# One gathered field of every fourth tile loaded row by row by SP, with a re-planned prologue, in a recommendation-model kernel

## What was changed

Three fields' worth of gathers leave GpSimd: the field 21 (`SP_FIELD`) of tiles 5, 9 and 13. SP loads its 128 rows each with one DMA per row, addressed by a register; registers are read eight numbers at a time from `sp_slots`. A quarter of a tile's rows is loaded per tile, over four tiles; ScalarE then copies them into `rows[1]` (`take_rows`) during the tile before their use. The Fori loops of VectorE, ScalarE and GpSimd take four tiles per turn in place of two, SP's loop is written out. In the prologue the high parts go through six PSUM banks in place of two and the candidates of tile 1 (fields 0 and 1) are summed before tile 0's transposes; the title product of tile 0 is cut in four with the moves of high parts between; the late pieces are split in smaller groups; the load of `q_row[1]` moves to ScalarE's queue.

```diff
--- before.py
+++ after.py
@@ -60,6 +60,13 @@
+SP_FIELD = G - 1
+SP_TILES = range(5, TILES - 2, 4)
+PER_TILE = P // 4
+HALF = P // 2
+AT_ONCE = 8
 CAND = BANK // EA - 1
@@ -68,7 +75,7 @@
-EARLY = JS * FROM.count(1)
+EARLY = 2 * JS
 EARLY_SLOTS, LATE_SLOTS = 8, 5
@@ -78,6 +85,7 @@
 TITLE_STAGES = [range(0, HI // 2), range(HI // 2, HI)]
+FIRST_STAGES = [range(n * HI // 4, (n + 1) * HI // 4) for n in range(4)]
@@ -98,6 +106,11 @@
     return [f for f in range(F) if f < G or f - G not in own_of(t)]
+def pooled_of(t):
+    return [f for f in range(G) if not (t in SP_TILES and f == SP_FIELD)]
@@ -138,13 +151,15 @@
         count16 = sb("count16", [Q, P], i16)
-        wneg = sb("wneg", [Q, WORDS])
         wsum = sb("wsum", [Q, WORDS])
...
         wrest = [sb(f"wrest{k}", [Q, WORDS]) for k in range(PARTS - 1)]
+        wneg = wrest[PARTS - 2]
+        sp_rows = sb("sp_rows", [P, EA])
@@ -171,12 +186,16 @@
         NR = TILES * OWN
+        NS = NR + 2 * len(SP_TILES)
         early_rows = rows[1][:].rearrange("p f e -> p (f e)")
-        own_row = early_rows[0:NR, 0:P].bitcast(i32)
-        own_neg = early_rows[0:NR, P:2 * P]
+        own_row = early_rows[0:NS, 0:P].bitcast(i32)
+        own_neg = early_rows[0:NS, P:2 * P]
         own_w = early_rows[0:NR, 2 * P:3 * P].bitcast(i32)
         own_m = early_rows[0:NR, 3 * P:4 * P].bitcast(i32)
-        own_q = sb("own_q", [NR, P], f16)
+        own_rows_all = sb("own_rows_all", [NS, P], f16)
+        own_q = own_rows_all[0:NR, :]
+        sp_slots = own_rows_all[NR:NS, :].bitcast(i32)
@@ -219,7 +238,11 @@
-        high_p = [pt[0][:].rearrange("p k n -> p (k n)")[:, 0:CW], pf[:, 0:CW]]
+        spare = [pt[0][:].rearrange("p k n -> p (k n)")[:, 0:CW], pf[:, 0:CW]]
+        spare += [pw[:, b, 0:CW] for b in range(BANKS)]
+        HIGH_IN = [0, 1, 0, 1] + [(0, 2, 3, 4, 5)[n % 5] for n in range(EARLY - 4)]
+        high_p = [spare[b] for b in HIGH_IN]
...
@@ -346,14 +372,10 @@
             sp.dma_start(fvalue[:], field_value).then_inc(values_loaded, 16)
-            for n in range(EARLY_SLOTS, EARLY_SLOTS + 2):
-                load_piece(n)
-            sp.wait_ge(q_written, 16)
-            load_q(1, 1)
-            for n in range(EARLY_SLOTS + 2, EARLY):
-                load_piece(n)
             sp.dma_start(w1_sb[:, 0:KB - 1, :],
                          w1[0:(KB - 1) * P, :].rearrange("(k p) n -> p k n", p=P)).then_inc(weights_loaded, 16)
+            for n in range(EARLY_SLOTS, EARLY):
+                load_piece(n)
             sp.dma_start(w1_sb[0:FREST, KB - 1, :], w1[(KB - 1) * P:F * E, :]).then_inc(weights_loaded, 16)
@@ -373,20 +395,36 @@
+            sp.wait_ge(q_written, 16)
             load_q(2, 0)
...
                 load_piece(n)
-            for t in range(2):
-                reload_q(t + 3, 1 - t)
-            reload_words(2)
-            with sp.Fori(1, PAIRS - 2) as u:
-                for s in range(2):
-                    sp.sem_inc(loads_begun, 1)
-                    reload_q(2 * u + s + 3, 1 - s)
-                reload_words(u + 2)
-            reload_q(TILES - 1, 1)
+            def load_rows(n, quarter):
+                t = SP_TILES[n]
+                if quarter == 0:
+                    sp.wait_ge(sp_slots_ready, 1)
+                    if n > 0:
+                        sp.wait_ge(rows_taken, n)
+                own_field = table[SP_FIELD * V:(SP_FIELD + 1) * V, :]
+                for p in range(quarter * PER_TILE, (quarter + 1) * PER_TILE, AT_ONCE):
+                    _, slots = nc.values_load_multi_w_load_instructions(
+                        sp_slots[2 * n + p // HALF:2 * n + p // HALF + 1, p % HALF:p % HALF + AT_ONCE],
+                        engines=[mybir.EngineType.SP], min_val=0, max_val=V - 1,
+                        skip_runtime_bounds_check_because="the row's number is clamped when it is made")
+                    for i, slot in enumerate(slots):
+                        sp.dma_start(sp_rows[p + i:p + i + 1, :], own_field[bass.ds(slot, 1), :]
+                                     ).then_inc(sp_loaded, 16)
+            for t in range(TILES - 3):
+                reload_q(t + 3, 1 - t % 2)
+                if t % 2 == 0 and t // 2 + 2 < PAIRS:
+                    reload_words(t // 2 + 2)
+                if t // 4 < len(SP_TILES):
+                    load_rows(t // 4, t % 4)
             sp.wait_ge(total_step, 6)
@@ -405,14 +443,14 @@
                     gather(t, f, gathered[t])
-            with pool.Fori(1, PAIRS - 1) as u:
-                for s in range(2):
-                    pool.wait_ge(index_ready, 2 * u + s + 1)
+            with pool.Fori(0, len(SP_TILES)) as v:
+                for n in range(4):
+                    pool.wait_ge(index_ready, 4 * v + n + 3)
                     pool.sem_inc(gathers_begun, 1)
-                    for f in range(G):
-                        gather(s, f, gathered[s])
+                    for f in pooled_of(n + 2):
+                        gather(n % 2, f, gathered[n % 2])
             pool.wait_ge(index_ready, TILES - 1)
@@ -528,12 +566,16 @@
                     dve.wait_ge(high_moved, n + 1)
-                    high = high_p[n % 2]
+                    high = high_p[n]
                 else:
...
                                         ALU.subtract).then_inc(rest_ready, 1)
+            def split(a, b):
+                for n in range(a, b):
+                    subtract_high(n)
@@ -544,13 +586,14 @@
                 dve.wait_ge(q_step, 3)
-                nc.vector.tensor_scalar(own_w, own_row, LO_BITS, None, ALU.arith_shift_right).then_inc(q_step, 1)
+                nc.vector.tensor_copy(sp_slots, own_row[NR:NS, 0:HALF]).then_inc(sp_slots_ready, 1)
+                nc.vector.tensor_scalar(own_w, own_row[0:NR, :], LO_BITS, None, ALU.arith_shift_right).then_inc(q_step, 1)
                 dve.wait_ge(q_step, 4)
...
                 dve.wait_ge(q_step, 6)
-                nc.vector.scalar_tensor_tensor(own_q[:], own_w, float(-QS), own_row, ALU.mult,
+                nc.vector.scalar_tensor_tensor(own_q, own_w, float(-QS), own_row[0:NR, :], ALU.mult,
                                                ALU.add).then_inc(q_step, 1)
@@ -587,12 +630,14 @@
-            def fields(u, s, prepared):
+            def extra_of(s):
+                return sum(len(gathered_of(n)) - G for n in range(s, 2, 2))
+            def fields(u, s, prepared, arrived=None):
                 t = 2 * u + s
-                extra = sum(len(gathered_of(n)) - G for n in range(s, 2, 2))
-                dve.wait_ge(gathered[s], G * 16 * u + (G + extra) * 16)
+                dve.wait_ge(gathered[s], G * 16 * u + (G + extra_of(s)) * 16 if arrived is None else arrived)
@@ -648,66 +693,74 @@
             prepare(1, 1)
-            one_hots(0, 0, [2])
-            for n in range(0, 2):
-                subtract_high(n)
-            one_hots(0, 0, [3])
-            for n in range(2, 6):
-                subtract_high(n)
+            one_hots(0, 0, [2, 3])
+            split(0, 2)
             one_hots(0, 1, [0])
-            for n in range(6, 10):
-                subtract_high(n)
+            split(2, JS)
             dve.wait_ge(own_constants_loaded, 48)
...
             own_one_hots(1, 1, 0)
+            split(JS, EARLY)
             one_hots(0, 1, [1])
-            for n in range(10, EARLY):
-                subtract_high(n)
+            look_up(1, 1, 0)
             dve.wait_ge(values_loaded, 16)
...
-            def tile(u, s):
+            def tile(u, s, arrived=None):
                 t = 2 * u + s
-                splitting = isinstance(t, int) and t == 0
-                def split(a, b):
-                    if splitting:
-                        for n in range(EARLY + a, EARLY + b):
-                            subtract_high(n)
-                fields(u, s, prepared=True)
+                fields(u, s, prepared=True, arrived=arrived)
                 one_hots(u + s, 1 - s, [2])
                 look_up(t + 1, 1 - s, 0)
-                split(0, LATE_SLOTS)
-                if not splitting:
-                    own_one_hots(t + 1, 1 - s, 2)
+                own_one_hots(t + 1, 1 - s, 2)
                 if s == 0:
...
                 one_hots(u + s, 1 - s, [3])
-                split(LATE_SLOTS, 2 * LATE_SLOTS)
                 if s == 0:
...
                 look_up(t + 1, 1 - s, 1)
-                if not splitting:
-                    own_one_hots(t + 1, 1 - s, 3)
+                own_one_hots(t + 1, 1 - s, 3)
                 second_bias(t, ph2, h2_summed, t + 1)
                 one_hots(u + 1, s, [0])
-                split(2 * LATE_SLOTS, 2 * JS)
-                if not splitting:
-                    look_up(t + 1, 1 - s, 2)
+                look_up(t + 1, 1 - s, 2)
                 dve.wait_ge(q_loaded[s], 16 * (u + 1 + s))
...
                 one_hots(u + 1, s, [1])
-                if not splitting:
-                    look_up(t + 1, 1 - s, 3)
-            for s in range(2):
```

(125 more changed lines are left out.)

## The program it belongs to

```python
B = 2048; F = 26; V = 12500; E = 32; VT = 6250; L = 20; DVF = 128; H1, H2 = (512, 256)
idx = Xi[:, :, 0]
f_idx = jnp.arange(F)[None, :]
fm_first_order = first_tables[f_idx, idx] * Xv
emb = second_tables[f_idx, idx] * Xv[:, :, None]
sum_emb = jnp.sum(emb, axis=1)
sum_sq = sum_emb * sum_emb
sq_sum = jnp.sum(emb * emb, axis=1)
fm_second_order = 0.5 * (sum_sq - sq_sum)
title_emb = jnp.sum(title_table[title_feature] * title_value[:, :, None], axis=1)
video_emb = video_feature @ video_W.T + video_b
deep_emb = jnp.concatenate([emb.reshape(B, F * E), title_emb, video_emb], axis=1)
x = jax.nn.relu(deep_emb @ W1 + b1)
x = jax.nn.relu(x @ W2 + b2)
total = jnp.sum(fm_first_order, axis=1) + jnp.sum(fm_second_order, axis=1) + jnp.sum(x, axis=1) + bias[0]
```

## Where the time went without the edit

| what | value |
| --- | --- |
| time, median of 3 (lowest to highest) | 467.81 us (466.91 to 468.07) |
| the profiled execution: time, span | 468.68 us, 466.9 us |
| TensorE busy (matmul) | 431.1 us, 92% |
| VectorE busy | 375.1 us, 80% |
| ScalarE busy | 243.0 us, 52% |
| GpSimd busy | 342.9 us, 73% |
| mean granted clock of TensorE | 0.967 of full speed |
| chain of work that ended last | GpSimd 68%, issue 23%, TensorE 7%, DMA 1% |

### Its profile

The page is one execution under the profiler, slowest core; times in us unless marked ns, Lnnn a source line. Parts: engine busy times, 40 slices in busy tenths (PEclk is TensorE's granted clock), DMA queues, the critical chain, the costliest instruction groups (busy, mean ns, idle before and its releaser), DMA issues.

```text
span 466.9 us, 13894 instructions
## 1 busy us (share of the span) xinstructions
PE 431.1 (92%) x5606; PEld 369.4 (79%) x5606; DVE 375.1 (80%) x635; ACT 243.0 (52%) x541; POOL 342.9 (73%) x363
## 2 busy tenths in 40 slices
PE   0659966999999999999999999999999999999997
PEld 0228855889898888989888798888979888898976
DVE  6995986598986898798977799877987979878732
ACT  1874845427283653718365272745627184562823
POOL 5775787777777777777777777777777777777772
PEclk9758987999999999999999999999999999999999
DMA  6796531111112111111101111121111111011110
GB/s 198 250 267 194 145 74 14 17 38 14 27 15 40 15 18 20 14 36 14 25 13 18 32 13 26 13 36 15 13 24 15 36 13 26 13 13 15 14 16 7
DMA packets 24343, 21.04 MB, mean 45 GB/s; under 512 B 8784, under 2 KB 23168, under 8 KB 24192
## 3 DMA queue, kind: packets, MB, share of 16 engines
q1 hardware_dynamic: 12608, 14.60, 10.5%
q0 software_dynamic: 11488, 6.09, 9.9%
q10 hardware_dynamic: 224, 0.03, 0.0%
HBM read 20.67 MB, written 0.02 MB: 44 GB/s over the span
## 4 chain that ended last, share of the span: by engine, by line
POOL 68%; issue 23%; PE 7%; DMA 1%; DVE 0%; ACT 0%; POOLq 0%; ACTq 0%; DVEq 0%
POOL rows L399 68%; PE pw L803 1%; PE pt L834 1%; PE pf L783 1%; PE pf L784 1%; PE pt L760 1%; DMA rows<-in_table,fslot 0%; PE pt L842 0%; DMA fbase<-in_field_base 0%; PE pf L874 0%; ACT xt L973 0%; PE pw L748 0%; DVE scaled L602 0%; PE pt L825 0%; PE pf L796 0%
## 5 line engine op out<-in xcount | busy, mean ns | idle before, releaser
L399 POOL DMA_INDIRECT rows<-in_table,fslot x359 | 342.7, 955 | 115.0 <-issue 111.7
L783 PE MATMUL pf<-own_high,q_hot 128*128 128x462 f32 x399 | 158.5, 397 | 2.3 <-DVE q_hot L564 2.3
L784 PE MATMUL pf<-own_rest,q_hot 128*128 128x462 f32 x399 | 149.7, 375 | 0.0
L928 ACT ACTIVATE weight<-pw 128x784 f32<-128x784 f32 x128 | 106.4, 866 | 35.5 <-PE pw L748 34.4
L834 PEld LDWEIGHTS pt<-xt,w_sb 128*128 128x128 f32 x840 | 97.8, 193 | 1.3
L834 PE MATMUL pt<-xt,w_sb 128*128 128x128 f32 x840 | 98.3, 277 | 0.0
L783 PEld LDWEIGHTS pf<-own_high,q_hot 128*128 128x128 f32 x399 | 75.9, 190 | 16.4 <-issue 5.4
L784 PEld LDWEIGHTS pf<-own_rest,q_hot 128*128 128x128 f32 x399 | 76.2, 191 | 7.7
L520 DVE TENSOR_TENSOR lo_hot<-lo,beside 128x2048 bf16<-128x2048 bf16 x64 | 77.6, 1212 | 0.0
L574 DVE SCALAR_TENSOR_TENSOR picked<-cand_of,ocand,pf 128x462 f32<-128x462 f32 x57 | 39.4, 691 | 36.1 <-PE pf L784 36.0
L936 ACT ACTIVATE title_sums<-pt 128x128 f32<-128x128 f32 x16 | 4.4, 276 | 109.6 <-PE pt L760 109.6
(11 more groups left out here) (125 smaller groups left out, 316.2 us busy)
## 6 DMA issues: line engine op xcount, KB each, us to landing
rows<-in_table,fslot POOLq DMA_INDIRECT x359, 2.4
piece<-in_own_table SPq DMA_DIRECT2D x10, 231.0 KB, 3.7
q_row<-q_rows SPq DMA_DIRECT2D x15, 128.0 KB
xt<-in_own_table SPq DMA_DIRECT2D x7, 231.0 KB, 3.9
w_sb<-in_w SPq DMA_DIRECT2D x1, 1536.0 KB
h<-in_own_table SPq DMA_DIRECT2D x6, 231.0 KB
weight<-in_video_t SPq DMA_DIRECT2D x1, 1024.0 KB
scaled<-in_own_table SPq DMA_DIRECT2D x4, 231.0 KB, 4.7
```

What stands on the lines that cost most here:

```text
L399: pool.indirect_dma_start(out=rows[s][:, f, :], out_offset=None, in_=table, in_offset=bass.IndirectOffsetOnAxis(ap=fslot[s][:, f:f + 1], a ...
L783: nc.tensor.matmul(pcand, hot[:, j, :], own_high[k][:, j, :], start=(j == 0), stop=False)
L784: last = nc.tensor.matmul(pcand, hot[:, j, :], own_rest[k][:, j, :], start=False, stop=(j == JS - 1))
L928: nc.scalar.activation(weight[:, :, first_item:first_item + n * GI].rearrange("p h (n i) -> p i h n", i=GI), pw[:, 2 * half:2 * half + 2, ...
```

## Timing with the edit

The kernel now needs 1.0% less time.

| | before | after |
| --- | --- | --- |
| time, median | 467.71 us (466.91 to 468.07, 4 runs) | 463.02 us (462.0 to 463.46, 4 runs) |
| ratio after / before | | 0.9896, 95% interval 0.9881 to 0.991 |
| profiled execution: span | 466.9 us | 461.6 us |

The account below looks back on a forecast made before the run. Gathers were taken to set the pace by only 0.4 us a tile, with TensorE the bound behind them. 467.8 - 2.5 (waits) - 0.3 (tail) + 0.2 (clock) = 465.2 us, range 463.0 to 467.6.

Parts of the forecast that it names:

- The gathers taken off: Tile loop: three gathers fewer on GpSimd, 3.75 us; only the 2.5 us TensorE waited from 126 to 428 us counts.
- The prologue: Before tile 1's transposes: work moved forward only lengthens TensorE's hole, as tile 1 awaits its gathers; no gain counted.
- The clock: Around tile 1's transposes, 75.0 to 78.8 us before: a longer TensorE hole ahead of them, 0.2 us lost.
- SP falling behind: SP's queue in the tile loop: loads above 0.86 us each make reloads late, about 474 us; chance of slower 0.11.
- The tail: End of the kernel: its last shares also wait for gathers, so perhaps another 0.3 us gained.

## Afterwards

### Why the prediction was wrong in size

The kernel was forecast to take 465.2 us, 0.56% less than before, and took 463.02 us, 1.04% less (interval 0.9% to 1.19%). The direction was right.

**The main cause.** Two gains add up, and the forecast had only one of them. Loading the rows of one field of tiles 5, 9 and 13 by SP takes three gathers off GpSimd, which set the loop's pace: with only that in the kernel before, the time fell by 0.54%, 2.5 us. The new prologue lets the gathers of tiles 0 and 1 finish sooner, above all because SP issues the first-layer weights earlier: with only the prologue, the time fell by 0.36%, 1.7 us. Together they gave 4.9 us, where the two add up to 4.2, within their intervals. Counted from the kernel after, going back to the old prologue costs 0.50%, 2.3 us, and giving the three gathers back to GpSimd 0.68%, 3.2 us.

**The gathers taken off: right.** The forecast took 3 x 1.25 = 3.75 us off GpSimd and let only 2.5 us count, what TensorE had waited for at its transposes, because its own work is about 27.1 us a tile. Measured alone the part gave 2.5 us. The 13 tiles from tile 1's transposes to tile 14's take 357.1 to 358.2 us in each of the four kernels with all gathers on GpSimd and 354.1 to 354.7 us in each of the four with SP's rows. What paces the loop now is TensorE: 354.28 / 13 = 27.25 us a tile, and after the change no transpose from 100 us on waited.

**The prologue: the step that failed.** The forecast said that tile 1 can't begin before its gathers land. That held. It went on to count no gain from the prologue, and minus 0.2 us for the clock, and so took the landing time as fixed. But the trace of before showed that GpSimd didn't issue these gathers every 1.25 us. It stood still for 2.96 us ahead of the 29th gather, and some later ones took 1.34 us or more in place of 0.94. The start of tile 1's transposes moved from 74.97 to 72.57 us between the two traces. About half of that move is luck of the trace of before, which holds one gather of 2.97 us that no other trace has: in the kernel with the old prologue and SP's rows they start at 73.75 us.

- The larger part of the prologue's gain is a load order that the forecast didn't weigh. SP now issues 1.5 MB of first-layer weights at 13.6 us in place of 25.95. The DMA engines' busy share from 36 to 42 us, when the first rows must land, is 0.93 in place of 1.06, and the 29th gather starts 3.10 us after the 28th in place of 3.91. Moving that load back alone, in the kernel after, made this step 4.87 us and cost 0.48% of the time, 2.2 us (the load went out at 29.34 us there, later than in the kernel before). Moving it forward in a kernel before whose late splits were already regrouped took the step from 4.03 to 1.78 us and gained 0.60%, 2.8 us.
- A smaller part, barely above the noise in the time, is VectorE in GpSimd's way. The late splits are 14 subtractions of VectorE during tile 0 that split table pieces, with both inputs in SBUF. In the kernel after, with these in groups of five as before, the ratio to the kernel before was 0.9916 in place of 0.9896, with overlapping intervals; in ones and twos in the kernel before they gained 0.12%, 0.5 us. In the eight traces 40 of the 51 gathers that begin during a late split take 1.08 to 1.42 us, one of them 2.97, in place of 0.94. The Trainium skill, "SBUF — State Buffer", section "Who interferes with whom", says that a VectorE instruction with two SBUF inputs contends with a GpSimd instruction that reads SBUF. The traces agree for this pair: the 53 gathers that begin during an early split, the same subtraction with one input in PSUM, all take 0.94 or 0.95 us.

**The clock: the 0.2 us wasn't seen.** The forecast expected a longer hole ahead of tile 1's transposes. It was shorter, 3.32 us in place of 4.67. TensorE ran the seven transposes at half clock as before (1.76 us in both traces, against 0.98 us at full clock). The granted clock of other stretches of the prologue changed from execution to execution (0.50 or 1.00 from 20 to 30 us in two kernels with the same prologue), and tile 1 didn't come later in the one with the lower clock there.

**SP falling behind: didn't happen.** The forecast's way to a slower kernel was that one-row loads cost SP more than 0.86 us each. With a read of eight row numbers for every eight loads they cost 0.51 us a row.

**The tail: 0.1 us in place of 0.3.** The forecast gave it 0.3 us, though no row showed that much. From tile 14's transposes to the end it took 34.75 us in place of 34.83.

**Open.** Why the new prologue as a whole gains less alone (0.36%, interval 0.17% to 0.56%) than two of its parts, the regrouped splits and the early weights, do together (0.72%, interval 0.58% to 0.85%) was not found; its ten runs spread over 2.8 us. What GpSimd waits for ahead of the 29th gather isn't named by the profile either: over the eight traces the step is the longer, the fuller the DMA engines are from 36 to 42 us (1.78 us at a share of 0.48, 2.39 to 3.10 at 0.92 to 0.93, 3.91 to 4.87 at 1.06 to 1.12). In seven of them the 29th gather starts 0.77 or 0.78 us after VectorE begins its product on tile 0's rows, for which it waits until they have landed, and 0.54 us after it in the eighth, where VectorE didn't wait. That fits a gather held until earlier ones have landed, which no run tests.

### What to carry to other kernels

When an engine that issues gathers sets the pace, list the start of each of its gathers through the prologue as well, and treat every step that is longer than the usual one as a cost that a change of load order or of another engine's instructions can move. Here a bulk load not needed for another 30 us was better placed early in its queue, before the time when the first gathered rows had to land. And where two engines run almost level, a cut on one is worth no more than the other's waits, here 2.5 of 3.75 us with the cut alone; that sum could be read from the rows and held.

### What the runs showed of the hardware

- A DMA for one row of 132 bytes costs SP's queue 0.51 us with its address from a register, reads of eight numbers at a time included (32 in 16.41 us); with 384 of them beside the gathers, these still start 1.25 us apart.
- GpSimd's gathers take 0.94 us each and start 1.25 us apart, but the 29th starts 1.8 to 4.9 us after the 28th, the later the busier the DMA engines are with bulk loads, though each gather moves only 17 KB (128 rows of 132 bytes).
- A gather that begins during a VectorE subtraction of 128x462 float32 with both inputs in SBUF takes up to 0.5 us longer (40 of 51 gathers, once 2 us); during the same subtraction with one input in PSUM it takes 0.94 or 0.95 us (53 of 53).
- One execution can hold an event of 2 us that the next hasn't: the gather of 2.97 us in the trace of before was missing in the two other traces with the late splits in groups of five. A reason built on one long record has to be seen in a second trace.
